# Block-diagonal v by five DMAs through DRAM, the q bias by one one-hot matmul, and new instruction orders

## The chip, the cores and the metric

The kernel runs on one core of a Trainium2 chip. The metric is the device time of one execution in microseconds (us). One execution before the change was also profiled; all rows below come from it.

## The reference

The input x is 8 sequences of 1024 rows and 256 channels, float32. Three residual sublayers follow each other: feed-forward, attention, feed-forward (the same weights in both), each on a normalised input.

```python
x = x + 0.5 * ffn(layernorm(x))
x = x + attn(layernorm(x))
x = x + 0.5 * ffn(layernorm(x))

def ffn(x):                       # x_prev is x shifted by one row in its sequence
    xr = mu_r * x + (1 - mu_r) * x_prev
    xk = mu_k * x + (1 - mu_k) * x_prev
    return sigmoid(xr @ W_r) * (square(relu(xk @ W_k)) @ W_v)

def attn(x):                      # 16 query heads of 16, 4 key/value heads
    q = x @ Wq + bq
    k = (x @ Wk + bk) @ Wc @ We
    v = (x @ Wv + bv) @ Wc @ We
    qf, kf = elu(q) + 1, elu(k) + 1
    num = sum over earlier rows s of (qf . kf_s) v_s      # causal linear attention
    den = sum over earlier rows s of (qf . kf_s) + 1e-6
    y = x + (num / den) @ Wo + bo
    return layernorm(y) * gamma + beta
```

## The kernel before

The work is cut into 32 steps. One step is 128 rows of two sequences (`p` = 0, 1). Every engine runs one loop of passes; in pass i it carries out a list of stages written by hand, `stage(work, lag)`, each for step i − lag. The lists (`body`) are the order of the engine's instructions, so an engine that waits in one stage holds up every later one. Engines are tied by semaphores alone; `after(engine, signal, k)` is the wait for step k of a signal.

The names: `f1` and `f2` are the two feed-forward sublayers, `a` is the attention between. On TensorE (PE) `layer_T` transposes a normalised tile into `bank_T`; `ffn_R`, `ffn_K` and `ffn_V` are the products with W_r, W_k and W_v into `bank_R`, `bank_K`, `bank_V`; `kv_product` and `q_product` form k, v and q in `bank_QKV`; `k_transpose`, `state_growth` and `scores` prepare the attention; `attend` multiplies the masked scores `am` with `vbd` and the query features with the running states `st`; `output_transpose` and `output_product` apply Wo into `bank_A`. On VectorE (DVE) `mix_k` and `mix_r` make `xk` and `xr`, `normalise_output` makes `den`, `rden` and `attn`, `causal_mask` makes `am`, `gate` makes `t1`. On GpSimd (POOL) `x1_sum`, `x3_sum`, `x1_and_beta` and `states` add tiles and the factors of the normalisations are computed. ScalarE (ACT) moves PSUM to SBUF with its functions. SyncE (SP) issues the DMAs.

`vbd` holds v spread block-diagonally over the four kv heads: partition j·32+s holds row s of each 32-row chunk of v, at head j alone, and zeros at the other heads. Before the change, PE spreads v over the partitions (`v_spread`, line 391: four matmuls with the 0/1 matrix `spread`), and DVE multiplies that with `vmask` into `vbd` (`block_diagonal_v`, line 737). The q bias is added by four matmuls, one for each group g (line 361). `bank_free` puts the waits that protect a PSUM bank before its next writer.

Of the kernel before, what the change touches and what calls it, by code (L numbers as in the profile page):

```python
# [10 lines left out]
P = 128  # L11
# [4 lines left out]
def macaron_program(nc, x, Wq, bq, Wk, bk, Wv, bv, Wc, We, Wo, bo, gamma, beta, W_r, W_k, W_v, mu_r, mu_k, out):  # L16
# [18 lines left out]
    with ctx:  # L35
# [47 lines left out]
        def ffn_buffers(n):  # L83
# [42 lines left out]
            "qf", "vbp", "vb", "Sp", "sp", "st", "Ap", "am", "Op", "den", "rden", "o", "oTp", "oT", "wp", "y", "ystats", "ymv",  # L126
# [18 lines left out]
        psVB = bank_A[:, 0].rearrange("q (c p n) -> q c p n", c=NC, p=2)  # L145
# [6 lines left out]
        stored = [sem("stored0"), sem("stored1")]  # L152
        consts, mask_step, const_copies = sem("consts"), sem("mask_step"), sem("const_copies")
        wT_done, wk_full, w_hi_done, w_lo_done = (sem(n) for n in ("wT_done", "wk_full", "w_hi_done", "w_lo_done"))
        setup_pe, setup_dve = sem("setup_pe"), sem("setup_dve")
# [15 lines left out]
        for dst, src in ((bq_rep, bq), (bo_rep, bo)):  # L171
            loads.append((dst[:], row(src).broadcast_to([KV, D])))
# [20 lines left out]
        def has(k):  # L193
            return 0 <= k <= LAST
# [19 lines left out]
        def _(sp_eng):  # L214
# [33 lines left out]
        def _(pe):  # L248
# [47 lines left out]
            def bank_free(k, own, *others):  # L296


                late = False
                for signal, step in others:  # L300
                    after(pe, signal, step)
                    late = late or not has(step)
                if late:
                    after(pe, own, k - 1)

# [21 lines left out]
            def ffn_R(k, f, other, other_k):  # L327
                after(pe, f.s["xr_lo"], k)
                bank_free(k, f.s["th"], (other.s["th"], k + other_k))
# [7 lines left out]
            def ffn_V(k, f, other, other_k):  # L337
                after(pe, f.s["ka_lo"], k)
                bank_free(k, f.s["t1"], (other.s["t1"], k + other_k))
# [7 lines left out]
            def kv_product(k, kT_k, S_k, O_k):  # L347
# [3 lines left out]
                bank_free(k, A["kf"], (A["kbd"], k + kT_k), (A["sp"], k + S_k), (A["o"], k + O_k))  # L351
# [228 lines left out]
        def _(dve):  # L580
# [137 lines left out]
            def k_feature(k):  # L718
                if k == 0:
                    attention_weights()  # L720
# [223 lines left out]
```

## Time and profile before

| | |
|---|---|
| median of 3 executions | 853.66 us (852.31 to 854.75) |
| the profiled execution, its own time | 857.62 us |
| its span, first to last instruction | 855.9 us |
| busy: PE, DVE, ACT, POOL | 779.2, 676.6, 407.3, 367.7 us |
| mean granted TensorE clock | 0.978 of full speed |

The profiled execution is 4 us longer than the median, and 1.7 us of it lie outside its span. A busy time is a sum over the whole span; what an engine waits for is read stage by stage.

### The profile page before, as it was taken

What the parts mean: (1) busy time and instruction counts of PE and PEld (TensorE: products, weight loads), DVE (VectorE), ACT (ScalarE), POOL (GpSimd) and SP (SyncE); (2) the same over time, 40 slices, a digit from 0 to 9 for tenths busy, and PEclk for the clock granted to TensorE, in tenths of its full rate; (3) what the DMA queues carried; (4) which work ended last, traced back from release to release, by engine and by line L of the source; (5) the groups of instructions that cost most, each with busy time, mean ns of one, the idle gap of its engine ahead of it and who ended that gap; (6) DMA issues with size and microseconds to landing.
All of it is one profiled execution on the core that took longest, in us unless ns stands there. A gap on an engine that the chain in (4) does not pass through costs nothing.

```text
span 855.9 us, 24666 instructions
## 1 busy us (share of the span) xinstructions
PE 779.2 (91%) x9727; PEld 660.0 (77%) x9727; DVE 676.6 (79%) x1532; ACT 407.3 (48%) x835; POOL 367.7 (43%) x609
## 2 busy tenths in 40 slices
PE   5599999999999999999999999999999999999885
PEld 4477888777788777788877778887777888777774
DVE  3547888888888888888888888888888888888763
ACT  3134555545445544444554444455444455545432
POOL 4224344444444344543444454344444444444322
PEclk9779999999999999999999999999999999999997
DMA  5000000000000000000000000000000000000001
GB/s 161 14 14 14 14 6 21 27 26 26 26 27 2 26 27 26 26 26 26 2 26 26 27 26 26 22 7 26 26 26 27 14 15 2 14 14 14 14 14 38
DMA packets 20850, 20.23 MB, mean 24 GB/s; under 512 B 2688, under 2 KB 20736, under 8 KB 20736
## 3 DMA queue, kind: packets, MB, share of 16 engines
q1 hardware_dynamic: 20736, 18.65, 7.1%
q8 instruction: 79, 1.29, 0.6%
q14 instruction: 35, 0.29, 0.1%
HBM read 10.26 MB, written 8.39 MB: 22 GB/s over the span
## 4 chain that ended last, share of the span: by engine, by line
PE 58%; DVE 21%; POOL 9%; issue 7%; ACT 3%; DMA 0%; POOLq 0%; DVEq 0%; ACTq 0%
PE bank_V L293 11%; PE bank_K L286 9%; PE bank_QKV L366 7%; DVE f_xk L680 7%; DVE f_xr L688 6%; PE bank_R L293 6%; PE bank_T L309 5%; PE bank_A L402 4%; PE bank_QKV L286 4%; PE bank_QKV L382 3%; PE bank_A L391 3%; POOL a_rstd L866 3%; DVE a_stats L643 3%; ACT h L477 2%; PE bank_QKV L361 2%
## 5 line engine op out<-in xcount | busy, mean ns | idle before, releaser
L286 PE MATMUL bank_K<-f_xk,wkT 128*128 128x256 f32 x512 | 129.5, 398 | 2.9 <-DVE f_xk L680 2.9
L286 PEld LDWEIGHTS bank_K<-f_xk,wkT 128*128 128x128 f32 x512 | 96.4, 198 | 18.4 <-DVE f_xk L680 3.3
L293 PE MATMUL bank_V<-wvT,f_ka_s 128*128 128x256 f32 x768 | 107.7, 290 | 1.1 <-DVE f_ka_s L701 1.0
L293 PE MATMUL bank_R<-wrT,f_xr_s 128*128 128x256 f32 x768 | 108.5, 291 | 0.0
L496 ACT ACTIVATE f_hT<-bank_T 128x512 f32<-128x512 f32 x64 | 38.4, 599 | 131.5 <-PE bank_T L309 131.5
L293 PEld LDWEIGHTS bank_V<-wvT,f_ka_s 128*128 128x128 f32 x768 | 95.4, 188 | 6.7 <-issue 5.0
L293 PEld LDWEIGHTS bank_R<-wrT,f_xr_s 128*128 128x128 f32 x768 | 97.1, 192 | 0.6 <-DVE f_xr_s L696 0.5
L680 DVE SCALAR_TENSOR_TENSOR f_xk<-f_d,muk,f_hT 128x256 f32<-128x256 f32 x128 | 86.8, 719 | 1.2
L688 DVE SCALAR_TENSOR_TENSOR f_xr<-f_d,mur,f_hT 128x256 f32<-128x256 f32 x128 | 83.8, 694 | 0.2 <-issue 0.2
L886 POOL TENSOR_TENSOR x<-x_in,f_t 128x512 f32<-128x512 f32 x32 | 46.1, 1439 | 85.0 <-DVE f_t L708 85.0
L871 POOL TENSOR_SCALAR f_negm<-f_mv 128x2 f32<-128x2 f32 x64 | 14.9, 233 | 136.0 <-DVE f_mv L647 133.4
L286 PE MATMUL bank_A<-wo_p,attnT 128*128 128x256 f32 x256 | 65.6, 400 | 0.0
L366 PE MATMUL bank_QKV<-h2T,wq_p 128*64 128x128 f32 x1024 | 64.7, 280 | 0.0
L553 ACT ACTIVATE attnT<-bank_A 128x512 f32<-128x512 f32 x32 | 19.1, 597 | 89.5 <-PE bank_A L309 89.5
L477 ACT ACTIVATE h<-x,a_nmr,a_rstd 128x256 f32<-128x256 f32 x64 | 34.9, 593 | 49.8 <-POOL a_nmr L874 49.8
L366 PEld LDWEIGHTS bank_QKV<-h2T,wq_p 128*64 128x64 f32 x1024 | 56.8, 139 | 2.3
L509 ACT ACTIVATE f_xr_s<-f_xr 128x512 fp32r<-128x512 f32 x64 | 40.4, 631 | 36.8 <-DVE f_xr L688 36.8
L871 POOL TENSOR_SCALAR a_negm<-a_mv 128x2 f32<-128x2 f32 x32 | 18.2, 568 | 92.4 <-DVE a_mv L647 92.4
L286 PEld LDWEIGHTS bank_A<-wo_p,attnT 128*128 128x128 f32 x256 | 47.1, 194 | 13.4 <-issue 8.1
L769 DVE TENSOR_TENSOR y<-bank_A,h 128x512 f32<-128x512 f32 x32 | 22.1, 691 | 43.8 <-PE bank_A L286 43.8
L752 DVE TENSOR_TENSOR am<-bank_A,causal 128x1024 f32<-128x1024 f32 x32 | 39.2, 1224 | 20.8 <-PE bank_A L402 20.8
L309 PE MATMUL bank_A<-ident,attn 128*128 128x128 f32 x128 | 20.9, 286 | 37.7 <-DVE attn L762 37.7
(135 smaller groups left out, 1725.9 us busy)
## 6 DMA issues: line engine op xcount, KB each, us to landing
x_in<-in_L_attn_x_dram SPq DMA_DIRECT2D x32, 256.0 KB, 3.0
out_dram<-x SPq DMA_DIRECT2D x32, 256.0 KB, 2.1
wk_raw<-in_L_ffn_W_k_dram SPq DMA_DIRECT2D x1, 256.0 KB, 3.4
wr_raw<-in_L_ffn_W_r_dram SPq DMA_DIRECT2D x1, 256.0 KB, 3.7
wv_raw<-in_L_ffn_W_v_dram SPq DMA_DIRECT2D x1, 256.0 KB, 4.4
wq_raw<-in_L_attn_Wq_dram SPq DMA_DIRECT2D x1, 256.0 KB, 2.9
wo_p<-in_L_attn_Wo_dram SPq DMA_DIRECT2D x8, 32.0 KB, 3.0
beta_rep<-in_L_attn_beta_dram SPq DMA_DIRECT2D x1, 128.0 KB, 3.8
```

Source lines behind the costliest of these rows:

```text
L286: last = mm(out_of, lhs_of(ci), rhs_of(ci), start=first and ci == 0, stop=ci == CI - 1, skip_group_check=not first)
L293: last = mm(out_of, lhs_of(hl, ci), rhs_of(hr, ci), start=n == 0, stop=n == len(terms) - 1)
L309: last = tr(ps[:, ci, p, :], src[:, p, ci * P:(ci + 1) * P], ident[:])
L366: last = mm(psQ[p * KV:(p + 1) * KV, g], wq_p[:, ci, g], h2T[:, k % 2, ci, p, :], start=False, stop=ci == CI - 1, skip_group_check=True)
L402: last = mm(psA[:, p, n].rearrange("q g t -> q (g t)"), kbd[p * KV:(p + 1) * KV, n].rearrange("q j s -> q (j s)"), qf[p * KV:(p + 1) * KV, ...
L477: last = activation(dst[:, p, :], src[:, p, :], ACT.Identity, bias=f.nmr[:, k % 2, p:p + 1], scale=f.rstd[:, k % 2, p:p + 1])
L496: activation(columns(f, k, 1), psT, ACT.Copy).then_inc(f.s["hT"], 1)
L509: activation(f.xr_s[:, 0], f.xr[:], ACT.Copy).then_inc(f.s["xr_hi"], 1)
L680: last = v.scalar_tensor_tensor(out=f.xk[:, ci], in0=f.d[:, ci], scalar=muk[:, ci:ci + 1], in1=columns(f, k, 0)[:, ci], op0=ALU.mult, op1= ...
L688: last = v.scalar_tensor_tensor(out=f.xr[:, ci], in0=f.d[:, ci], scalar=mur[:, ci:ci + 1], in1=columns(f, k, 0)[:, ci], op0=ALU.mult, op1= ...
L752: v.tensor_tensor(am[:].rearrange("q p c g t -> q (p c g) t"), psA.rearrange("q p c g t -> q (p c g) t"), causal[:].unsqueeze(1).broadcast ...
L886: g_.tensor_tensor(x1[:, k % 3], x_in[:, k % XR], f1.t1[:], ALU.add).then_inc(f1.s["y"], 1)
```

## The change

Five things are changed.

- `v_spread`, `block_diagonal_v` and their constants go. After `v_copy` has filled `vaug`, SP writes it to a DRAM tensor (`v_rows`, 128 rows of 544 bytes), waits until that has landed, and issues four DMAs, one for each head j, that read it into `vbd`: 32 partitions with 8 pieces of 17 floats (68 bytes) each. `attend` waits for the four (`vb_done`).
- The q bias is one matmul of 512 columns: `bq_s` holds the biases of group g in row g, and the 0/1 matrix `pick` selects that row for the columns of group g.
- The lists of stages get new orders and lags on PE, ACT, DVE and POOL; the f2 products run one or two passes later.
- Waits that other waits already imply are left out, or kept for the first or the last steps alone; `bank_free` goes.
- The load of x for step k+4 no longer waits for `x1_sum`; it stands on SP behind the DMAs of `spread_v` and the store of the pass before.

```diff
+        pick_f, pick = sb("pick_f", KV, G), sbr("pick", KV, G, P)
+        v_dram = nc.dram_tensor("v_rows", [2, P, 2, VW], F32, kind="Internal").ap()
...
             def load_ahead(k):
                 if has(k + 4):
-                    after(sp_eng, f1.s["y"], k + 4 - XR)
                     load(k + 4)
+
+            def spread_v(k):
+                if k == 0:
+                    sp_eng.wait_ge(const_copies, 1)
+                after(sp_eng, A["vaug"], k)
+                sp_eng.dma_start(v_dram[k % 2], vaug[:, k % 2].rearrange("q p j d -> q p (j d)")).then_inc(v_written, 16)
+                sp_eng.wait_ge(v_written, 16 * (k + 1))
+                for j in range(J):
+                    sp_eng.dma_start(vbd[j * C:(j + 1) * C, k % 2, :, :, j],
+                                     v_dram[k % 2, :, :, j * V1:(j + 1) * V1].rearrange("(n s) p d -> s p n d", n=NC)
+                                     ).then_inc(vb_done[k % 2], 16)
...
             def body(stage):
                 stage(load_ahead, 0)
+                stage(spread_v, 0)
                 stage(store, 5)
...
             def q_product(k, O_k):
-                after(pe, A["hT"], k)
-                bank_free(k, A["qf"], (A["o"], k + O_k))
-                for g in range(G):
-                    mm(psQ[:, g], bq_s[:, g].rearrange("q p n -> q (p n)"), sel[:], start=g == 0, stop=False,
-                       skip_group_check=True)
+                mm(bank_QKV[:, 0], bq_s[:], pick[:].rearrange("q g t -> q (g t)"), start=True, stop=False,
+                   skip_group_check=True)
...
-            def v_spread(k, A_k, OT_k):
-                after(pe, A["vaug"], k)
-                bank_free(k, A["vb"], (A["am"], k + A_k), (A["oT"], k + OT_k))
-                for n in range(NC):
-                    last = mm(psVB[:, n].rearrange("q p (j d) -> q p j d", j=J),
-                              spread[:, n].rearrange("q j s -> q (j s)"),
-                              vaug[:, k % 2, :, :, 0:HD], start=True, stop=True)
-                last.then_inc(A["vbp"], 1)
...
             def attend(k, q_k, kv_k, kT_k, S_k):
                 after(pe, A["am"], k)
                 after(pe, A["st"], k)
-                after(pe, A["vb"], k)
-                bank_free(k, A["o"], (A["qf"], k + q_k), (A["kf"], k + kv_k), (A["vaug"], k + kv_k),
-                          (A["kbd"], k + kT_k), (A["sp"], k + S_k))
+                pe.wait_ge(vb_done[k % 2], 16 * J * (k // 2 + 1))
...
             def body(stage):
+                stage(ffn_K, 1, f1, f2, -4)
+                stage(output_transpose, 3, 0)
+                stage(ffn_V, 6, f2, f1, 4)
+                stage(layer_T, 2, a, f1, 1, f2, -2)
+                stage(output_product, 3, 0)
+                stage(kv_product, 2, -1, -1, -1)
+                stage(q_product, 2, -1)
                 stage(k_transpose, 2, 0, -1, -1)
-                stage(v_spread, 2, -1, -1)
-                stage(ffn_R, 1, f1, f2, -4)
...
             def v_copy(k):
-                after(dve, A["ek"], k)
-                after(dve, A["Sp"], k - 2)
-                after(dve, A["vbp"], k - 2)
-                v.tensor_copy(vaug[:, k % 2, :, :, 0:HD],
-                              psKV[:, :, KV:].rearrange("q p (j d) -> q p j d", j=J)).then_inc(A["vaug"], 1)
-
-            def k_feature(k):
                 if k == 0:
                     attention_weights()
                 after(dve, A["ek"], k)
-                after(dve, A["kTp"], k - 1)
-                after(dve, A["Sp"], k - 1)
+                if k >= 2:
+                    dve.wait_ge(v_written, 16 * (k - 1))
+                v.tensor_copy(vaug[:, k % 2, :, :, 0:HD],
+                              psKV[:, :, KV:].rearrange("q p (j d) -> q p j d", j=J)).then_inc(A["vaug"], 1)
...
-            def block_diagonal_v(k):
-                after(dve, A["vbp"], k)
-                after(dve, A["Op"], k - 2)
-                for p in range(2):
-                    last = v.tensor_tensor(vbd[:, k % 2, p, :, :, 0:HD],
-                                           psVB[:, :, p].rearrange("q c (j d) -> q c j d", j=J),
-                                           vmask[:].unsqueeze(1).broadcast_to([P, NC, J, HD]), ALU.mult)
-                last.then_inc(A["vb"], 1)
```

The new orders at the places that matter here follow as the built programs have them, from a pass in the middle. First PE from the end of one `attend` to the output product, before the change (`bank_R<-wrT,f2_xr_s` is `ffn_R` of f2, `bank_A<-ident,attn` is `output_transpose`, `bank_T<-ident,h2` is `layer_T` of the attention):

```order
L309 MATMUL bank_T<-ident,f1_h 128x128 x4
L293 MATMUL bank_R<-wrT,f2_xr_s 128x256 x12
L309 MATMUL bank_A<-ident,attn 128x128 x4
L286 MATMUL bank_K<-f2_xk,wkT 128x256 x4
L437 MATMUL bank_A<-bo_s,sel 128x512
L286 MATMUL bank_A<-wo_p,attnT 128x256 x4
L309 MATMUL bank_T<-ident,h2 128x128 x4
L286 MATMUL bank_K<-f1_xk,wkT 128x256 x4
```

And the same stretch of PE now, beginning with the last matmuls of `attend`:

```order
L413 MATMUL bank_QKV<-st,qf 32x68 x16
L315 MATMUL bank_T<-ident,f2_h 128x128 x4
L302 MATMUL bank_K<-f1_xk,wkT 128x256 x4
L315 MATMUL bank_A<-ident,attn 128x128 x4
L309 MATMUL bank_V<-wvT,f2_ka_s 128x256 x12
L315 MATMUL bank_T<-ident,h2 128x128 x4
L425 MATMUL bank_A<-bo_s,sel 128x512
L302 MATMUL bank_A<-wo_p,attnT 128x256 x4
```

What stands between `attend` and `output_transpose` is now the transposes of f2 and `ffn_K` of f1; the transposes of `h2` moved behind `ffn_V` of f2.

Next, PE from `kv_product` to `attend`, before (`wq_p` is `q_product`, `ident,kf` is `k_transpose`, `vaug,kf` is `state_growth`, `qf,kbd` is `scores`, `vbd,am` begins `attend`):

```order
L286 MATMUL bank_QKV<-wkv,h2T 128x128 x4
L361 MATMUL bank_QKV<-sel,bq_s 128x128 x4
L366 MATMUL bank_QKV<-h2T,wq_p 64x128 x16
L293 MATMUL bank_V<-wvT,f2_ka_s 128x256 x12
L374 MATMUL bank_QKV<-ident,kf 128x128
L391 MATMUL bank_A<-vaug,spread 128x128 x4
L293 MATMUL bank_R<-wrT,f1_xr_s 128x256 x12
L382 MATMUL bank_QKV<-vaug,kf 64x68 x8
L402 MATMUL bank_A<-qf,kbd 128x128 x8
L309 MATMUL bank_T<-ident,f2_h 128x128 x4
L293 MATMUL bank_V<-wvT,f1_ka_s 128x256 x12
L417 MATMUL bank_QKV<-vbd,am 32x68 x16
```

And now:

```order
L302 MATMUL bank_QKV<-wkv,h2T 128x128 x4
L368 MATMUL bank_QKV<-pick,bq_s 128x512
L373 MATMUL bank_QKV<-h2T,wq_p 64x128 x16
L379 MATMUL bank_QKV<-ident,kf 128x128
L309 MATMUL bank_R<-wrT,f1_xr_s 128x256 x12
L315 MATMUL bank_T<-ident,f1_h 128x128 x4
L309 MATMUL bank_V<-wvT,f1_ka_s 128x256 x12
L385 MATMUL bank_QKV<-vaug,kf 64x68 x8
L394 MATMUL bank_A<-qf,kbd 128x128 x8
L309 MATMUL bank_R<-wrT,f2_xr_s 128x256 x12
L302 MATMUL bank_K<-f2_xk,wkT 128x256 x4
L407 MATMUL bank_QKV<-vbd,am 32x68 x16
```

The four matmuls with `spread` are gone, the bias is one matmul, and `ffn_R` and `ffn_K` of f2 now stand just ahead of `attend`.

Last, DVE around `normalise_output` (`den`, `rden`, `attn`), before (`f2_xk` and `f2_xr` are the mixes of f2, `a_stats` the statistics that lead to `h2`):

```order
L708 SCALAR_TENSOR_TENSOR f1_t1<-f1_th,bank_V 128x512
L680 SCALAR_TENSOR_TENSOR f2_xk<-f2_d,muk,f2_hT 128x256 x2
L688 SCALAR_TENSOR_TENSOR f2_xr<-f2_d,mur,f2_hT 128x256 x2
L757 TENSOR_SCALAR den<-bank_QKV 128x32
L759 RECIPROCAL rden<-den 128x32
L762 TENSOR_TENSOR attn<-bank_QKV,rden 128x512
L643 BN_STATS a_stats<-x1 128x6 x2
L647 BN_AGGR a_mv<-a_stats 128x2 x2
```

And now:

```order
L713 TENSOR_TENSOR am<-bank_A,causal 128x1024
L621 BN_STATS a_stats<-x1 128x6 x2
L625 BN_AGGR a_mv<-a_stats 128x2 x2
L668 TENSOR_TENSOR f2_xr_s<-f2_xr,f2_xr_s 128x512
L653 SCALAR_TENSOR_TENSOR f1_xk<-f1_d,muk,f1_hT 128x256 x2
L718 TENSOR_SCALAR den<-bank_QKV 128x32
L720 RECIPROCAL rden<-den 128x32
L722 TENSOR_TENSOR attn<-bank_QKV,rden 128x512
```

The mixes of f2 no longer stand between `gate` of f1 and `normalise_output`; they come in the next pass, behind it, and `a_stats` comes ahead of it.

## Rows read from the trace of the kernel before

**Rows 1.** Busy time of each engine in one pass in the middle, then clock, DMA.

```profile
390.00:415.07 25.07, 23.67 (x307) 20.08 (x305) 21.05 (x48) 12.60 (x27) 11.35 (x18) 1.00 0.07 23
```

**Rows 2.** Timeline of PE at the ends: start, us, instructions [idle before <-releaser].

```profile
106.43 0.49 PE L437 MATMUL bank_A<-bo_s,sel 64*128 64x512 f32 x1
...
808.87 0.50 PE L437 MATMUL bank_A<-bo_s,sel 64*128 64x512 f32 x1
...
839.90 1.11 PE L309 MATMUL bank_T<-ident,f_h 128*128 128x128 f32 x4 [6.87 <-ACT f_h L477]
```

**Rows 3.** Timeline of PE in one pass in the middle.

```profile
405.29 0.66 PE L309 MATMUL bank_A<-ident,attn 128*128 128x128 f32 x4 [1.24 <-DVE attn L762]
405.78 1.89 PE L286 MATMUL bank_K<-f_xk,wkT 128*128 128x256 f32 x8
407.60 0.49 PE L437 MATMUL bank_A<-bo_s,sel 64*128 64x512 f32 x1
408.02 1.99 PE L286 MATMUL bank_A<-wo_p,attnT 128*128 128x256 f32 x8
410.18 0.66 PE L309 MATMUL bank_T<-ident,h 128*128 128x128 f32 x4 [0.16 <-ACT h L477]
...
414.05 0.66 PE L361 MATMUL bank_QKV<-sel,bq_s 64*128 64x128 f32 x4
414.63 1.97 PE L366 MATMUL bank_QKV<-h2T,wq_p 128*64 128x128 f32 x32
416.53 1.69 PE L293 MATMUL bank_V<-wvT,f_ka_s 128*128 128x256 f32 x12
...
418.17 1.06 PE L391 MATMUL bank_A<-vaug,spread 128*128 128x128 f32 x8
418.98 1.67 PE L293 MATMUL bank_R<-wrT,f_xr_s 128*128 128x256 f32 x12
420.58 0.99 PE L382 MATMUL bank_QKV<-vaug,kf 32*64 32x68 f32 x16
...
424.60 0.68 PE L417 MATMUL bank_QKV<-vbd,am 128*32 128x68 f32 x32
...
427.04 0.66 PE L309 MATMUL bank_T<-ident,f_h 128*128 128x128 f32 x4
```

**Rows 4.** Timeline of DVE in the same pass.

```profile
400.30 1.90 DVE L680 SCALAR_TENSOR_TENSOR f_xk<-f_d,muk,f_hT 128x256 f32<-128x256 f32 x2
402.12 1.89 DVE L688 SCALAR_TENSOR_TENSOR f_xr<-f_d,mur,f_hT 128x256 f32<-128x256 f32 x2
403.94 0.18 DVE L757 TENSOR_SCALAR den<-bank_QKV 128x32 f32<-128x32 f32 x1
...
406.78 0.88 DVE L680 SCALAR_TENSOR_TENSOR f_xk<-f_d,muk,f_hT 128x256 f32<-128x256 f32 x2
414.67 0.28 DVE L715 COPY vaug<-bank_QKV 128x128 f32<-128x128 f32 x1
...
419.26 0.76 DVE L737 TENSOR_TENSOR vbd<-bank_A,vmask 128x256 f32<-128x256 f32 x2 [1.29 <-PE bank_A L391]
...
422.71 1.22 DVE L752 TENSOR_TENSOR am<-bank_A,causal 128x1024 f32<-128x1024 f32 x1 [0.65 <-PE bank_A L402]
```

**Rows 5.** Timeline of POOL in the same pass.

```profile
400.46 1.46 POOL L886 TENSOR_TENSOR x<-x_in,f_t 128x512 f32<-128x512 f32 x1 [2.63 <-DVE f_t L708]
```

**Rows 6.** The page: a DMA queue (packets, MB, share of 16 engines), issues (median us to landing).

```profile
q1 hardware_dynamic: 20736, 18.65, 7.1%
...
out_dram<-x SPq DMA_DIRECT2D x32, 256.0 KB, 2.1
...
wv_raw<-in_L_ffn_W_v_dram SPq DMA_DIRECT2D x1, 256.0 KB, 4.4
...
muk<-in_L_ffn_mu_k_dram SPq DMA_DIRECT2D x1, 1.0 KB, 3.3
```

**Rows 7.** Timeline of SP's issues near the start.

```profile
6.59 0.60 SPq L226 DMA_DIRECT2D bkc<-in_L_attn_bk_dram  x1
```

More of the change, by code:

```diff
@@ L170, in macaron_program @@
         loads.append((wq_raw[:], Wq.rearrange("(o q) c -> q o c", q=P)))
-        for dst, src in ((bq_rep, bq), (bo_rep, bo)):
-            loads.append((dst[:], row(src).broadcast_to([KV, D])))
+        loads.append((bo_rep[:], row(bo).broadcast_to([KV, D])))
+        for half in range(2):
+            for p in range(2):
+                loads.append((bq_raw[half * C:half * C + G, p].rearrange("g (j f) -> g j f", j=J),
+                              bq.rearrange("(j g f) -> g j f", j=J, g=G)))
         for dst, src in ((beta_rep, beta), (gamma_rep, gamma)):
@@ L294, in split_product @@
                 return last
[L296 to L304, printed above, removed]
             def transposes(ps, src, done):
@@ L327, in ffn_R @@
             def ffn_R(k, f, other, other_k):
-                after(pe, f.s["xr_lo"], k)
-                bank_free(k, f.s["th"], (other.s["th"], k + other_k))
+                if (f is f1 and k == 0) or (f is f2 and k >= 30):
+                    after(pe, f.s["xr_lo"], k)
+                if f is f2:
+                    after(pe, other.s["th"], k + other_k)
+                if f is f2 and k == LAST:
+                    after(pe, f.s["th"], k - 1)
                 if f is f1 and k == 0:
@@ L337, in ffn_V @@
             def ffn_V(k, f, other, other_k):
-                after(pe, f.s["ka_lo"], k)
-                bank_free(k, f.s["t1"], (other.s["t1"], k + other_k))
+                if f is f1 or (f is f2 and k >= 30):
+                    after(pe, f.s["ka_lo"], k)
                 if f is f1 and k == 0:
@@ L531, in exp_k @@
                 after(act, A["kvp"], k)
-                after(act, A["kf"], k - 1)
                 activation(ek[:], psKV[:, :, 0:KV], ACT.Exp, bias=-1.0).then_inc(A["ek"], 1)
@@ L536, in exp_q @@
                 after(act, A["qp"], k)
-                after(act, A["qf"], k - 1)
                 activation(eq[:], psQ, ACT.Exp, bias=-1.0).then_inc(A["eq"], 1)
@@ L541, in block_diagonal_k @@
                 after(act, A["kTp"], k)
-                after(act, A["Ap"], k - 1)
                 if k == 0:
@@ L699, in ka_low @@
             def ka_low(k, f):
-                after(dve, f.s["ka_hi"], k)
+                if f is f1 or (f is f2 and k >= 29):
+                    after(dve, f.s["ka_hi"], k)
                 v.tensor_tensor(f.ka_s[:, 1], f.ka[:], f.ka_s[:, 0].bitcast(F32),
@@ L854, in attention_masks @@
                     keep(kmask[q], HD - 1, [[HD, J]], -1)
+                in_turn(g_.memset(pick_f[:], 0.0))
+                for half in range(2):
+                    q = slice(half * C, (half + 1) * C)
+                    in_turn(g_.affine_select(out=pick_f[q], in_=pick_f[q], compare_op=ALU.not_equal, fill=1.0, base=0,
+                                             pattern=[[-1, G]], channel_multiplier=1))
                 in_turn(g_.memset(sel_f[:], 0.0))
```

224 lines of the change are left out of this document (94 added, 130 removed).

## The prediction

> **What bounds the kernel now.** I read the busy times stage by stage first. In a pass in the middle PE is busy for 23.67 of 25.07 us at the full clock (1.00, that is 2.4 GHz), DVE for 21.05, ACT and POOL for about half [rows 1]. So PE sets the pace, with 1.4 us a pass lost. Then the length of the kernel by its passes: the bias matmul of the output product for step 2 starts at 106.43, for step 30 at 808.87 [rows 2]; 28 passes, 25.09 each, and 32 of them make 803 of the 855.9 us. The other 53 are filling and draining. Then PE's timeline of one pass, to see where the 1.4 us are: 1.24 before the transposes of `attn`, which wait for DVE, and 0.16 before those of `h2`, which wait for ACT [rows 3]. The chain of waits runs through the same places, and DVE's timeline gives the reason: between `gate` and `normalise_output` stand the four mixes of f2, from 400.30 to 403.94; only then does `den` start, and PE's transposes follow 1.35 us later, at 405.29 [rows 3, 4].
>
> The mixes of f2 are also slow. Two mixes take 1.90 and 1.89 us there, against 0.88 for the same two of f1 [rows 4]. POOL's `x1_sum` starts at that very time, at 400.46 for 1.46 us, and its `x3_sum` stands right behind [rows 5]. The Trainium skill ("SBUF — State Buffer", section Who interferes with whom) says that a VectorE instruction with two SBUF inputs contends with a GpSimd instruction that reads SBUF, and one with at most one SBUF input, outside the two-port modes, does not. By that rule, these rows agree: a mix reads two SBUF tiles.
>
> **The change, PE.** Work that goes: the four matmuls with `spread`, 418.17 to 418.98, so 0.81 us. The q bias: four matmuls take 0.58 (414.05 to 414.63); no row has the new one, but the bias of the output product is also one float32r matmul of 512 columns from 64 rows, and takes 0.42 from start to next start (407.60 to 408.02) [rows 3]. I take 0.42, a gain of 0.16; if the one matmul costs as much as the four, the gain is 0. Everything else on PE stays, in another order.
>
> The wait for `attn`: after `attend` there are now the f2 transposes (0.41 to 0.5) and `ffn_K` (1.82, 405.78 to 407.60 [rows 3]) as cover, 2.2 us against the 1.35 that `normalise_output` needs [rows 3, 4]. This holds if DVE is free when `attend` ends. Between `scores` and the end of `attend` PE has R (1.60), K (1.82) and `attend` (2.44, 424.60 to 427.04), 5.9 us [rows 3]; DVE has four groups between, of which `causal_mask` with 1.22 is the longest [rows 4], so at most 4.9 us. So DVE is there a microsecond early, and 1.24 us go. If it came 0.9 us after the end of `attend`, the wait would begin to return.
>
> The wait for `h2`: `x1_sum` started at 400.46 and the transposes of `h2` at 410.18 [rows 3, 5], so this chain took 9.7 us, with the mixes of f2 and `normalise_output` in DVE's way. In the new order the transposes come in the next pass; between `ffn_V` of f1 and them PE has `state_growth` and `scores` (2.0, the 4.02 from 420.58 to 424.60 less a transpose 0.41 and V 1.61), R 1.60, K 1.82, `attend` 2.44, transposes 0.5, K 1.82, transposes 0.5 and V 1.6, together 12.3 us [rows 3]. It fits, so 0.16 goes.
>
> What no wait uncovers: the other PE waits (`xk`, `xr`, `ka`, `hT`, `kf`, `kbd`, `qf`, `am`, `st`), laid against the new order by the same durations, come out with 0.9 us or more to spare; the tightest is `attn` (2.2 − 1.35).
>
> A pass: 25.09 − 1.24 − 0.16 − 0.81 − 0.16 = **22.72 us**, 2.37 less.
>
> **DVE and POOL.** DVE loses the two `vbd` products, 0.76, and the 1.29 that it waits before them [rows 4]. In the new order POOL's `x3_sum` and `x1_and_beta` come to lie beside `normalise_output` (PSUM input) and the statistics (one input); that gives up to 2.0 us (twice 1.9 − 0.88) back. DVE then needs 18.3 to 20.3 us of 22.72, and does not bound the pass. At nothing, then, covered by PE's pass; were the sums beside two-input work again, 20.3.
>
> **The DMAs.** They are the added wait. Time that they have: from the end of `kv_product` to `attend` PE does the bias 0.42, q 1.90, R 1.60, then `state_growth`, `scores`, one transpose and V (4.02, 420.58 to 424.60), R 1.60 and K 1.82, together 11.36 us [rows 3]. Time that they need: `vaug` ends 0.9 us after `kv_product` (414.05 to 414.95; I take 0.7, since `kf` now comes after it) [rows 3, 4]. The write into DRAM lands 2.1 us after its issue, if it goes as a store of 256 KB does [rows 6]; I add 0.2 for the two wake-ups. SP issues one DMA each 0.6 us [rows 7], so the fourth goes out 1.8 later. A read of 256 pieces is nearest to the load of `muk`, which also has 256 separate pieces (4 bytes each) and lands after 3.3 us [rows 6]. Sum 0.7 + 2.3 + 1.8 + 3.3 = **8.1 us**, 3.3 to spare: the wait costs nothing.
>
> Bounds: with the slowest landing of the trace, 4.4 [rows 6], for both, the chain is 0.7 + 4.6 + 1.8 + 4.4 = 11.5, just uncovered. The 1024 pieces of a step are 64 for each of the 16 engines. A packet in this trace, mostly of 1 KB, takes 0.071 × 855.9 × 16 / 20736 = 47 ns [rows 6], and 64 make 3.0 us; if they drain only behind the first issue, and a landing follows, it is 0.7 + 2.3 + 0.6 + 3.0 + 3.3 = 9.9. I keep the 8.1, since `muk` is nearest in kind.
>
> Behind SP's wait for `v_written` stand four reads, the store and the next load of x. The store needs `x3_sum` of two passes ago, and x is loaded three passes ahead, so nothing waits for them. Behind PE's wait for `vb_done` stands everything on PE. `v_copy` also waits for the write of two steps before, long landed.
>
> **Waits left out** cost nothing where they had long been met; ahead of PE's instructions I find no idle time but the 1.4 us, and take 0. **The order of filling and draining:** f2's products run one or two passes later. At the start, the spreading and set-up copies go, about 2 us before the first `attend`. At the end, one more `ffn_V` comes behind the last f2 transposes, which now start at 839.90 after 6.87 us of waiting [rows 2]; the clock is low behind such a wait and matmuls cost more (the transposes 1.11 against 0.66 [rows 3]), about 2 us. I take the two as even, ± 6.
>
> **Sum:** 32 × 2.37 = 75.8 us. The profiled execution's span would be 855.9 − 75.8 = 780.1 and its own time 781.8 (857.62 before). The median of the runs shown is 0.46% below that execution, so 75.8 is worth 75.5 there: 853.66 − 75.5 = **778 us**.
>
> **Rivals.**
> - *The stall moves.* PE's 1.4 us come back elsewhere, for DVE, ACT or POOL are late at a place that my laying-out has as free (`attn` has only 0.9 to spare, and DVE, ACT and POOL wait in order). For it: the wait before `attn` came only from what DVE's list has ahead of `normalise_output`, and every list is new. Against: each of the three is idle for over 2 us of 22.72 a pass. Then only work is saved, 0.97 a pass: 853.66 − 31 = 823 us.
> - *Small pieces.* At twice the mean packet, 94 ns, 64 pieces take 6.0, the chain 0.7 + 2.3 + 0.6 + 6.0 + 3.3 = 12.9, and `attend` waits 1.5 us a pass: 778 + 48 = 826. For it: nothing in the trace moves 68-byte pieces on all engines at once. Against: the 4-byte pieces of `muk` landed in 3.3 among 256 KB loads [rows 6]. The Trainium skill ("DMA: Bandwidth & Descriptors", Specifications) speaks for it: below 512 bytes a transfer is not at line rate, since the engine reads, modifies and writes. No run here shows that yet.
> - *Slower.* The same wait decides from a chain of 11.36 + 2.37 = 13.7 us, 107 ns a piece. At four packets' time, 188 ns, the chain is 18.9, the wait 7.5 a pass, and the time 778 + 240 = 1018.
> - *The change doesn't act:* the gains are eaten by waits of about 2.4 a pass, 854 ± 2.
>
> **Numbers.** Forecast 0.68 (766 to 790), stall moves 0.14, small pieces 0.09, slower 0.06, no change 0.03. Within 0.3% is what a measurement of this kernel cannot tell from no change. Faster: 0.68 + 0.14 + 0.09 = 0.91; same 0.03; slower 0.06. Below the forecast's range I allow for shorter gaps between PE's groups now that waits are gone (0.4 a pass, 13 us): 760. Above, the range takes in the stall that moves: 825.
>
> **What would show it.** A pass of 22.7 us on PE, no idle before the transposes of `attn` and `h2`, f2's mixes at 0.88 for two, `vbd` landed 3 us ahead of `attend`, and the clock at 1.00 through the middle. Wrong would be: PE idle before `attend` behind a DMA; a piece of over 100 ns; or DVE at work on other things when `attend` ends.

## The result and the profile after

The changed kernel takes **765.16 us** (median of 4 executions, 763.99 to 768.16), against 853.11 in the same session (4 executions, 852.31 to 854.75). The ratio is 0.8972, with a 95% interval of 0.894 to 0.9005: about 88 us, or 10%, are saved. The forecast was 778 (766 to 790 for the forecast itself, 760 to 825 as the whole range). The profiled execution took 766.33, with a span of 764.6 against 855.9. Ratios are taken without executions that are over 1.5% longer than the shortest of the same kernel; below, that is one of the four with three times the reads.

First the page of the profile after: busy times, the granted TensorE clock in 40 slices, the DMA queue (packets, MB, share of 16 engines), and the issues of the store and of the new DMAs (KB each, median us to landing).

```profile
PE 727.5 (95%) x9375; PEld 620.4 (81%) x9375; DVE 582.7 (76%) x1464; ACT 403.3 (53%) x835; POOL 363.2 (48%) x610
...
PEclk9769999999999999999999999999999999999997
...
q1 hardware_dynamic: 60160, 23.06, 12.4%
...
out_dram<-x SPq DMA_DIRECT2D x32, 256.0 KB, 2.4
v_rows<-vaug SPq DMA_DIRECT2D x32, 68.0 KB, 1.6
vbd<-v_rows SPq DMA_DIRECT2D x128, 17.0 KB, 2.3
```

Then the window of one pass in the middle, which answers to [rows 1]. Its bounds are two starts of the bias matmul of the output product, at L425 now (L437 in [rows 2]).

```profile
410.18:432.23 22.05, 22.05 (x294) 18.88 (x293) 17.88 (x46) 12.51 (x26) 11.18 (x18) 1.00 0.14 32
```

A pass takes 22.05 us instead of 25.07, and PE is busy through all of it (22.05), at the full clock (1.00), so nothing but PE's own work is left on the path. DVE has 17.88 of 22.05. PE's timeline of this pass shows it group by group (start, us, instructions, idle before):

```profile
410.18 0.50 PE L425 MATMUL bank_A<-bo_s,sel 64*128 64x512 f32 x1
...
412.84 1.16 PE L302 MATMUL bank_QKV<-wkv,h2T 128*128 128x128 f32 x8
413.93 0.49 PE L368 MATMUL bank_QKV<-pick,bq_s 64*128 64x512 f32 x1
414.35 1.97 PE L373 MATMUL bank_QKV<-h2T,wq_p 128*64 128x128 f32 x32
...
421.82 1.69 PE L309 MATMUL bank_R<-wrT,f_xr_s 128*128 128x256 f32 x12
423.35 1.89 PE L302 MATMUL bank_K<-f_xk,wkT 128*128 128x256 f32 x8
425.17 0.68 PE L407 MATMUL bank_QKV<-vbd,am 128*32 128x68 f32 x32
...
427.61 0.66 PE L315 MATMUL bank_T<-ident,f_h 128*128 128x128 f32 x4
428.10 1.89 PE L302 MATMUL bank_K<-f_xk,wkT 128*128 128x256 f32 x8
429.83 0.60 PE L315 MATMUL bank_A<-ident,attn 128*128 128x128 f32 x4
430.19 1.68 PE L309 MATMUL bank_V<-wvT,f_ka_s 128*128 128x256 f32 x12
431.70 0.60 PE L315 MATMUL bank_T<-ident,h 128*128 128x128 f32 x4
432.23 0.50 PE L425 MATMUL bank_A<-bo_s,sel 64*128 64x512 f32 x1
```

Against [rows 3]: no idle time stands before the transposes of `attn` (1.24 before the change) or of `h2` (0.16); the q bias takes 0.42 from start to next start (413.93 to 414.35) instead of 0.58; the `spread` matmuls are gone. DVE's timeline answers to [rows 4]:

```profile
405.69 0.19 DVE L718 TENSOR_SCALAR den<-bank_QKV 128x32 f32<-128x32 f32 x1 [2.05 <-PE bank_QKV L413]
...
409.22 0.88 DVE L653 SCALAR_TENSOR_TENSOR f_xk<-f_d,muk,f_hT 128x256 f32<-128x256 f32 x2
410.01 0.88 DVE L660 SCALAR_TENSOR_TENSOR f_xr<-f_d,mur,f_hT 128x256 f32<-128x256 f32 x2
...
414.34 0.29 DVE L693 COPY vaug<-bank_QKV 128x128 f32<-128x128 f32 x1 [1.02 <-ACT ek L520]
```

The hand-over has turned round: DVE now stands idle for 2.05 us before `den`, until PE's `attend` ends. The two mixes of f2 (409.22 and 410.01) take 0.88 instead of 1.90. Last SP's issues of one step (one row holds the four reads), to be read with the landing times above:

```profile
414.66 0.33 SPq L243 DMA_DIRECT2D v_rows<-vaug  x1
416.26 2.53 SPq L246 DMA_DIRECT2D vbd<-v_rows  x4
418.83 0.60 SPq L252 DMA_DIRECT2D out_dram<-x  x1
```

`kv_product` ends at 413.93, and `vaug` 0.7 later. The write and its wait take 1.6 (414.66 to 416.26). The four reads go out 0.63 apart, so the last at 418.16, and its landing, 2.3 later, is at 420.5. `attend` begins at 425.17, 4.7 us after that. Not every step is like this one. In three of the 32 the reads go out 3.3 to 3.5 us behind the write, as here:

```profile
304.39 0.33 SPq L243 DMA_DIRECT2D v_rows<-vaug  x1
307.93 2.53 SPq L246 DMA_DIRECT2D vbd<-v_rows  x4
```

Even then some 2.8 us are left, and `attend` doesn't wait.

### The profile page after: what moved, and what is told of

Its sections match the earlier page's. It is cut to its first block, busy times and chain, and to the rows that moved or that the text cites. A ratio compares the mean times of both kernels' runs of the same rounds, so it can differ in the third digit from the quotient of the medians.

```text
span 764.6 us, 22158 instructions
## 1 busy us (share of the span) xinstructions
PE 727.5 (95%) x9375; PEld 620.4 (81%) x9375; DVE 582.7 (76%) x1464; ACT 403.3 (53%) x835; POOL 363.2 (48%) x610
## 3 DMA queue, kind: packets, MB, share of 16 engines
q1 hardware_dynamic: 60160, 23.06, 12.4%
## 4 chain that ended last, share of the span: by engine, by line
PE 94%; DVE 3%; ACT 1%; DMA 1%; POOL 1%; issue 0%; POOLq 0%; SPq 0%; DVEq 0%
PE bank_K L302 15%; PE bank_R L309 13%; PE bank_V L309 12%; PE bank_QKV L373 8%; PE bank_A L302 8%; PE bank_T L315 6%; PE bank_QKV L413 5%; PE bank_QKV L407 5%; PE bank_QKV L302 5%; PE bank_A L394 4%; PE bank_QKV L385 4%; PE bank_A L315 2%; PE bank_A L425 2%; PE bank_QKV L368 2%; PE bank_QKV L362 1%; PE bank_QKV L379 1%
## 5 line engine op out<-in xcount | busy, mean ns | idle before, releaser
L825 POOL TENSOR_SCALAR y_veps<-y_mv 128x2 f32<-128x2 f32 x32 | 17.9, 561 | 190.1 <-DVE y_mv L625 190.1
L844 POOL TENSOR_TENSOR x<-x_in,f_t 128x512 f32<-128x512 f32 x32 | 40.6, 1270 | 130.9 <-DVE f_t L684 130.9
L668 DVE TENSOR_TENSOR f_xr_s<-f_xr,f_xr_s 128x512 fp32r<-128x512 f32 x64 | 45.4, 709 | 23.7 <-ACT f_xr_s L492 23.7
L653 DVE SCALAR_TENSOR_TENSOR f_xk<-f_d,muk,f_hT 128x256 f32<-128x256 f32 x128 | 56.0, 479 | 0.1
L660 DVE SCALAR_TENSOR_TENSOR f_xr<-f_d,mur,f_hT 128x256 f32<-128x256 f32 x128 | 56.0, 479 | 0.0
L718 DVE TENSOR_SCALAR den<-bank_QKV 128x32 f32<-128x32 f32 x32 | 6.1, 192 | 65.0 <-PE bank_QKV L413 65.0
L648 DVE TENSOR_TENSOR f_d<-f_hT 128x512 f32<-128x512 f32 x64 | 43.5, 680 | 10.3 <-ACT f_hT L479 10.3
L684 DVE SCALAR_TENSOR_TENSOR f_t<-f_th,bank_V 128x512 f32<-128x512 f32 x64 | 43.8, 685 | 9.6 <-PE bank_V L309 9.6
L827 POOL TENSOR_TENSOR f_rstd<-f_veps,neg_half 128x2 f32<-128x2 f32 x64 | 47.9, 749 | 5.3
L464 ACT ACTIVATE f_h<-x,f_nmr,f_rstd 128x256 f32<-128x256 f32 x64 | 35.0, 594 | 24.4 <-POOL f_nmr L834 24.4
```

Source lines behind the costliest of these rows:

```text
L648: v.tensor_tensor(f.d[:], columns(f, k, 1), columns(f, k, 0), ALU.subtract).then_inc(f.s["d"], 1)
L653: last = v.scalar_tensor_tensor(out=f.xk[:, ci], in0=f.d[:, ci], scalar=muk[:, ci:ci + 1], in1=columns(f, k, 0)[:, ci], op0=ALU.mult, op1= ...
L660: last = v.scalar_tensor_tensor(out=f.xr[:, ci], in0=f.d[:, ci], scalar=mur[:, ci:ci + 1], in1=columns(f, k, 0)[:, ci], op0=ALU.mult, op1= ...
L668: v.tensor_tensor(f.xr_s[:, 1], f.xr[:], f.xr_s[:, 0].bitcast(F32), ALU.subtract).then_inc(f.s["xr_lo"], 1)
L684: v.scalar_tensor_tensor(out=f.t1[:], in0=f.th[:], scalar=1.0, in1=psV, op0=ALU.add, op1=ALU.mult).then_inc(f.s["t1"], 1)
L827: g_.tensor_tensor(rstd[:, k % 2], veps[:], neg_half[:], ALU.pow).then_inc(done, 1)
```

## The experiments

Each is the changed kernel with one edit, unless another base is named. Times are medians; ratios are to the kernel before, run in the same session. A pass is measured between two starts of the output product's bias matmul in the middle of the trace.

**The three sources of the gain.** First v is spread by PE and DVE again, within the new orders (with the wait for `x1_sum` before the load of x):

```diff
-                stage(spread_v, 0)
+                stage(v_spread, 2)          # PE, behind k_transpose
+                stage(block_diagonal_v, 2)  # DVE, behind q_feature
```

> The new orders, but v is spread again by four matmuls on PE (behind the transpose of kf) and two masks on DVE (behind q_feature), without the five DMAs. Theory (PE's work alone sets the pass, all else is covered): a pass of 22.05 + 0.81 = 22.9 us, 765 + 26 = 791 us. Rival (DVE also paid for v: its masks and the wait of scores for them show): over 23.3 a pass, above 805. Rival (PE had hidden the spreading): 22.05 and 765.

Measured: 793.16 us (790.83 to 795.07), ratio 0.9274 [0.9246, 0.9303]; the pass is 22.95 (422.02 to 444.97), 0.90 more. Then the four bias matmuls:

```diff
-                mm(bank_QKV[:, 0], bq_s[:], pick[:].rearrange("q g t -> q (g t)"), start=True, stop=False,
+                for g in range(G):
+                    mm(psQ[:, g], bq_s[:, g].rearrange("q p n -> q (p n)"), sel[:], start=g == 0, stop=False,
```

> The changed kernel with the q bias by four matmuls of 128 columns as before. Theory: 0.16 us a pass more, 22.2 us and 770 in all. Rival (one matmul of 512 columns costs as much as the four): 22.05 and 765.

Measured: 770.73 us (769.82 to 771.17), ratio 0.9012 [0.8988, 0.9036]; the pass is 22.21, 0.16 more. Both edits together leave the new orders and the left-out waits alone:

> The new orders and the waits left out, with v spread by TensorE and VectorE and with four bias matmuls, as before the change. Theory: the three gains add up, so the orders alone are worth 25.07 - 22.05 - 0.90 - 0.16 = 1.96 us a pass: a pass of 23.1 us, 797 to 800 us. Rival: the v product costs TensorE more or less in company with the four matmuls, or VectorE, now with the vbd products, becomes late and a wait returns: a pass of 23.5 us or more, over 808 us.

Measured: 802.22 us (801.08 to 803.33), ratio 0.9396 [0.9368, 0.9423]. PE's timeline of this kernel, two starts of the same matmul:

```profile
406.77 0.50 PE L426 MATMUL bank_A<-bo_s,sel 64*128 64x512 f32 x1
...
429.89 0.50 PE L426 MATMUL bank_A<-bo_s,sel 64*128 64x512 f32 x1
```

A pass of 23.12. So the orders are worth 25.07 − 23.12 = 1.95 us, and the three add up: 1.95 + 0.90 + 0.16 = 3.01 of 3.02. The median lies 2 us above the upper end of what the theory said. The pass is as forecast; 32 × 1.07 makes 34 of the 37 us by which this kernel is longer than the changed one, and the rest lies outside the full passes.

The opposite way: the kernel before with v through DRAM, in the old orders.

```diff
+                stage(spread_v, 0)
-                stage(v_spread, 2, -1, -1)
-                stage(block_diagonal_v, 2)
```

> The kernel before with one part alone: v by the five DMAs, old orders, old bias, old waits. Theory (the parts add up): 25.09 - 0.81 = 24.3 us a pass, the waits for attn and h2 still there with 1.2 and 0.2, about 827. Rival (without the two masks DVE comes earlier and the wait for attn shrinks as well): 23.1 to 23.8, 790 to 812. Rival (the DMAs are not covered in the old order): above 25 a pass, 850 or more.

Measured: 829.56 us (828.58 to 833.38), ratio 0.9709 [0.9678, 0.9741]; the pass is 24.24 (416.91 to 441.15), so v is worth 0.83 there. The wait for `attn` stays, as PE's timeline of this kernel shows:

```profile
438.83 0.66 PE L319 MATMUL bank_A<-ident,attn 128*128 128x128 f32 x4 [1.25 <-DVE attn L748]
```

**The waits that were left out**, all put back, `bank_free` included:

> The changed kernel with all the waits that were left out put back, orders and DMAs unchanged. The pass came out 0.67 us shorter than forecast. Theory (the surplus comes from PE's refilling after each stall and from which group follows which, not from the waits): 22.05 us a pass, 765 within 2. Rival (each wait on PE costs its sequencer time even when it is met): 22.4 to 22.7 a pass, 776 to 787.

Measured: 765.15 us (764.73 to 767.83), ratio 0.8961 [0.8933, 0.8988]; the pass is 22.05. Waits that are already met cost nothing that can be measured.

**What a stall costs.** In that kernel, `output_transpose` is put back right behind the f2 transposes, so that only they cover `normalise_output`:

```diff
-                stage(ffn_K, 1, f1, f2, -4)
                 stage(output_transpose, 3, 0)
+                stage(ffn_K, 1, f1, f2, -4)
```

> The changed kernel (all waits put back, for the order's sake) with output_transpose straight behind the f2 transposes, so that ffn_K of f1 no longer covers normalise_output. Theory (the cover is what took the wait away, and a stall costs its idle time and some 0.15 of refilling): idle 0.84 before the transposes of attn, as at the end of the changed kernel where that ffn_K is missing, a pass of 23.0 to 23.1, 796 to 800. Rival (only idle time counts): 22.9. Rival (DVE's new order alone took it away): 22.05 and 765.

Measured: 799.54 us (794.91 to 803.6), ratio 0.9345 [0.9311, 0.9379]; the pass is 23.11. PE's timeline of this kernel:

```profile
425.64 0.66 PE L326 MATMUL bank_T<-ident,f_h 128*128 128x128 f32 x4
427.13 0.66 PE L326 MATMUL bank_A<-ident,attn 128*128 128x128 f32 x4 [0.84 <-DVE attn L754]
427.62 1.89 PE L303 MATMUL bank_K<-f_xk,wkT 128*128 128x256 f32 x8
```

So in the new order the cover is needed: without it the wait is back. The row shows 0.84 idle, but a pass is 1.06 longer. From the f2 transposes to those of `attn` it is 1.49, of which 0.65 is not idle, where the same group takes 0.49 in the changed kernel (427.61 to 428.10): with no wait behind it, the next group starts while this one, by its row of 0.66, still runs; before a wait, that overlap of 0.16 is lost. So the stall cost 1.00. The transposes of `attn` take 0.49 instead of 0.36, but that is no part of the stall: transposes ahead of `ffn_K` take 0.49 without a wait too (the same 427.61 to 428.10). The other 0.06 is the sum of such differences between groups that stand beside others now.

**The neighbours.** PE's groups take a little more or less by what stands beside them: `ffn_K` of f1 takes 1.73 now (428.10 to 429.83), between the transposes of f2 and those of `attn`, and took 1.90 behind those of `h2`. To see whether a swap moves the pass, the transposes of f1 are put ahead of `ffn_R` of f1 (again in the kernel with all waits):

```diff
-                stage(ffn_R, 1, f1, f2, -5)
                 stage(layer_T, 0, f1, a, -2, f2, -4)
+                stage(ffn_R, 1, f1, f2, -5)
```

> The changed kernel (all waits put back) with the f1 transposes ahead of ffn_R of f1 instead of behind it: the same matmuls with other neighbours. Theory (groups cost by what follows: R 1.51 before transposes, 1.60 before V; V 1.62): 0.1 to 0.2 us a pass more, 22.2 and 769 to 772. Rival (neighbours don't matter): 22.05 and 765.

Measured: 767.61 us (766.28 to 770.42), ratio 0.8993 [0.8969, 0.9018]; the pass stays 22.05. The forecast of a longer pass was wrong, but single groups did change: `ffn_V` of f1 takes 1.52 (416.10 to 417.62) instead of 1.62 (418.19 to 419.81 in the changed kernel), and the transposes of `kf` take 0.16 (414.07 to 414.23) instead of 0.08 (416.25 to 416.33). In this swap they cancel.

**How far the DMAs are from the path.** The reads of each step are made two and three times: four or eight more DMAs of the same form, into a tile that nothing reads, ahead of the four that count. (SP's wait for the added reads of the step before is left out here.)

```diff
+                for u in range(1):      # range(2) in the second kernel
+                    for j in range(J):
+                        sp_eng.dma_start(vx[j * C:(j + 1) * C, u, :, :, j],
+                                         v_dram[k % 2, :, :, j * V1:(j + 1) * V1].rearrange("(n s) p d -> s p n d", n=NC)
+                                         ).then_inc(vx_done, 16)
```

> The changed kernel with four more reads of the same pieces into a spare tile ahead of the four, 2.5 us of issuing on SP. Theory (the last read lands 4.7 us ahead of attend): covered, 22.05 a pass and 765. Rival (the DMAs are just in time, and the pass hangs on them): 2 us or more a pass, above 820.

Measured: 766.3 us (765.86 to 768.4), ratio 0.8979 [0.8961, 0.8996]; the pass stays 22.05: covered, as expected.

> The same with eight more reads ahead, 5.0 us. Theory: 0.3 to 1.0 us beyond the 4.7 that are free, a wait of PE before attend, 22.4 to 23.0 a pass, 775 to 798. Rival (more slack than the median landing tells): 22.05, 765. Rival (the many small pieces choke the DMA engines): above 24 a pass.

Measured: 819.64 us (812.32 to 833.93), ratio 0.957 [0.952, 0.962]. The wait came, but larger than expected: 40.5 us of idle time before the 32 `attend`, 1.27 a step on the mean, in a span 46.0 longer. The landings stay at 2.2, so the pieces don't choke the engines; what took longer stands on SP. Eight reads are issued in 5.2 us, not 5.0; in 15 steps the twelve take 0.4 to 1.2 longer still; and three writes take 3.0 to 3.2 instead of 1.6. PE's timeline of this kernel shows two of those three:

```profile
332.77 0.68 PE L417 MATMUL bank_QKV<-vbd,am 128*32 128x68 f32 x32 [2.05 <-DMA vbd<-v_rows]
...
337.19 3.57 PE L312 MATMUL bank_K<-f_xk,wkT 128*128 128x256 f32 x8
...
498.89 0.68 PE L417 MATMUL bank_QKV<-vbd,am 128*32 128x68 f32 x32 [2.01 <-DMA vbd<-v_rows]
...
501.82 1.89 PE L312 MATMUL bank_K<-f_xk,wkT 128*128 128x256 f32 x8
```

Behind 2.05 us of waiting `ffn_K` takes 3.57; behind 2.01 us the same matmuls take 1.89 as ever. The windows of the same kernel around the first of the two (behind the busy times: the granted clock, the DMA share, GB/s) say why:

```profile
290.00:330.00 40.00, 39.21 (x445) 33.73 (x444) 32.90 (x84) 22.13 (x47) 17.90 (x30) 1.00 0.16 27
330.00:340.00 10.00, 7.95 (x143) 6.37 (x142) 4.65 (x14) 3.29 (x7) 5.57 (x10) 0.69 0.25 61
```

The clock fell from 2.4 to 1.2 GHz for part of the second window. From 498.89 to 506.00 it was 1.00. Taken from each `attend` to the transposes of `attn`, the clock is below 1.00 in two of the 32 steps, behind waits of 3.92 and 2.05 us.

With one more write and its wait in the same chain, the price of an exposed chain is to be seen:

```diff
+                sp_eng.dma_start(v_dram0[k % 2], vaug[:, k % 2].rearrange("q p j d -> q p (j d)")).then_inc(v_first, 16)
+                sp_eng.wait_ge(v_first, 16 * (k + 1))
```

> As the kernel with three times the reads, and one more write of v with its wait ahead of the write that counts (an added tensor, not read). Theory: the chain of DMAs is now exposed, so a write with its wait, 1.6 us to landing and some 0.5 for issue and wake-up, lengthens each pass one to one: 25.5 us a pass against about 23.4, 880 to 895 us. Rival: passes of 23.4 are set by contention of the added reads on the queue and not by the chain's length, and the time stays within 10 us of the 819.6 of that kernel.

Measured: 926.88 us (903.62 to 936.45). The executions differ by 33 us, and the profiled one is the shortest, 903.62, at a mean clock of 0.922 (the others 0.885 to 0.901). It is still 1.06 of the kernel before (852.86): both theories miss. PE's timeline and, in the second fence, the windows of this kernel:

```profile
421.86 0.68 PE L420 MATMUL bank_QKV<-vbd,am 128*32 128x68 f32 x32 [2.87 <-DMA vbd<-v_rows]
...
426.38 3.46 PE L315 MATMUL bank_K<-f_xk,wkT 128*128 128x256 f32 x8
...
714.21 0.68 PE L420 MATMUL bank_QKV<-vbd,am 128*32 128x68 f32 x32 [3.10 <-DMA vbd<-v_rows]
...
717.14 1.89 PE L315 MATMUL bank_K<-f_xk,wkT 128*128 128x256 f32 x8
```

```profile
401.53:418.99 17.46, 17.46 (x153) 14.87 (x151) 15.45 (x40) 9.65 (x22) 7.35 (x13) 1.00 0.13 17
418.99:421.86 2.87, 0.00 (x1) 0.03 (x1) 0.46 (x2) 1.32 (x3) 2.65 (x6) 1.00 0.47 84
421.86:429.68 7.82, 7.82 (x141) 6.46 (x141) 3.96 (x12) 1.57 (x3) 2.77 (x4) 0.56 0.15 47
```

The chain itself grew one to one: the idle time is 94.9 us in all, 1.70 more a step than with three times the reads, and the write costs 1.6. But the span grew by 91.3 us, 2.85 a step. Behind the wait of 2.87 us PE works at a clock of 0.56 and needs 7.82 us from `attend` to the transposes of `attn`, where the changed kernel needs 4.66 (425.17 to 429.83). That wait is paid a second time through the clock. The wait of 3.10 us at 714.21 is not: `ffn_K` takes 1.89 behind it. Over the 32 steps, in the same stretch, the clock is below 1.00 in 21: behind all ten waits of 3.13 us and more, and behind 11 of the 22 from 2.05 to 3.10. So the length of the wait alone does not tell whether the clock falls; what else does is open.

**The filling of the pipeline.** In the changed kernel `ffn_R` of step 0 waits 3.10 us for `f_xr_s`. Step 0's `mix_r` is put right behind its `mix_k` on DVE:

```diff
                 stage(mix_k, 0, f1)
+                stage(mix_r_first, 0)      # mix_r of f1, for step 0 alone
```

> Step 0's mix_r of f1 stands right behind its mix_k on VectorE; all else as after the change. Theory: the filling is 3.6 us later than before the change because ffn_R of step 0 waits 3.10 us for f_xr_s and the next groups follow late, so the head gets 1 to 3 us shorter, the passes stay 22.05, and the time is 762 to 764 us. Rival: the transposes of the attention of step 0 set the head by another chain (x1, statistics), and nothing changes: 765 us.

Measured: 767.18 us (763.95 to 768.39), ratio 0.898 [0.8947, 0.9012]: no change, and PE waits as long as before:

```profile
18.61 2.93 PE L309 MATMUL bank_R<-wrT,f_xr_s 128*128 128x256 f32 x12 [3.10 <-DVE f_xr_s L676]
...
55.55 0.68 PE L407 MATMUL bank_QKV<-vbd,am 128*32 128x68 f32 x32 [1.33 <-DVE am L721]
```

So `mix_r` alone was not what was late. The next suspect is ACT's order: it rounds W_r and W_v for the first time in `r_high` of step 0, which now stands behind `k_relu` of step 0, and this waits for `ffn_K`. So, in addition, for step 0 alone:

```diff
+                stage(r_high_first, 2)     # r_high of f1 with the weights, for step 0 alone
                 stage(k_relu, 2, f1)
                 stage(k_square, 6, f2)
```

> After the change, but for step 0 alone: ScalarE rounds W_r, W_v and xr ahead of its relu (which waits for ffn_K), and mix_r stands right behind mix_k on VectorE. Theory: ffn_R of step 0 waited 3.10 us because the rounded weights stood behind that relu, as VectorE's low parts at 16.50 to 18.30 show; now it starts behind ffn_K without a wait, the statistics of the first x1 come 2 to 3 us earlier, so does the first attend (52.55 us after the change, at the same clocks), passes stay 22.05, and the time is 762 to 764 us. Rival: a later chain of the filling (the attention weights on VectorE, whose wait is 2.48 us) sets the first attend, the idle time moves there, and the time is 765 to 767.

Measured: 762.83 us (760.18 to 764.4), ratio 0.8949 [0.8936, 0.8963]. PE's timeline, first of the changed kernel, then of this one:

```profile
18.44 2.93 PE L309 MATMUL bank_R<-wrT,f_xr_s 128*128 128x256 f32 x12 [3.10 <-DVE f_xr_s L668]
...
52.55 1.14 PE L407 MATMUL bank_QKV<-vbd,am 128*32 128x68 f32 x32 [1.33 <-DVE am L713]
```

```profile
15.28 1.93 PE L309 MATMUL bank_R<-wrT,f_xr_s 128*128 128x256 f32 x12 [0.32 <-DVE f_xr_s L685]
...
50.60 0.68 PE L407 MATMUL bank_QKV<-vbd,am 128*32 128x68 f32 x32 [1.33 <-DVE am L730]
```

The wait of `ffn_R` of step 0 shrinks from 3.10 to 0.32, and it starts 3.2 us earlier: ACT's order was the cause. Whether it would do without the earlier `mix_r` is not tried. The first `attend` comes 2.0 earlier, but that proves little: the clock while filling differs from execution to execution, and with the same wait of 3.10 the first `attend` stands at 55.55 in the kernel with `mix_r` first and at 52.55 in the changed one. The median is the lowest of all kernels here and where the theory put it; the interval of its ratio overlaps that of the changed kernel, so the gain in time is not shown.

## Why the prediction was right, and where it was off

**The bound.** PE set the pace before and sets it now. DVE does not bound the pass: it is busy for 17.88 us of 22.05, where 18.3 to 20.3 were forecast.

**The two waits.** Both went, as worked out, and no other came up in the pass, so the rival of the stall that moves falls. The cover of `attn` is 2.22 us (427.61 to 429.83) against a forecast of 2.2. The cover alone is not what is new, as PE's timeline of the kernel before shows:

```profile
401.97 0.66 PE L309 MATMUL bank_T<-ident,f_h 128*128 128x128 f32 x4
402.38 1.67 PE L293 MATMUL bank_R<-wrT,f_xr_s 128*128 128x256 f32 x12
```

`attend` ended at 401.97, and `ffn_R` covered 2.08 us from there (to 404.05); but DVE was at the mixes of f2 until 403.94. Now DVE is free 2.05 us before `attend` ends. So, by the rows, what removed the wait is DVE's new order; PE's had to keep a cover as long, and the experiment that takes this cover away has the wait again. Whether DVE's order alone would have done in PE's old order is not shown: no run has it.

The step that was mis-sized is the price of the waits: the sum took the idle rows, 1.24 + 0.16 = 1.40 a pass, and the orders alone are worth 1.95. Group by group, from start to next start, `ffn_R` of f2 with the wait for `attn` behind it has lost 1.38 (2.91 from 402.38 to 405.29, now 1.53 from 421.82 to 423.35), and the output product with the wait for `h2` behind it 0.23 (2.16 from 408.02 to 410.18, now 1.93): 1.61 where the idle rows say 1.40, since a group that a wait follows also loses its overlap with the next. The experiment with the uncovered `attn` shows the same surcharge directly (0.84 idle, 1.00 lost). The other 0.34 is in groups that have other neighbours now: `ffn_K` of f1 is 0.17 shorter, the transposes of `attn` 0.13 and those of `h2` 0.04, with small differences of both signs in the others. What sets these is open.

**v and the bias.** 0.81 was forecast for the four `spread` matmuls; 0.83 in the old orders and 0.90 in the new were measured (in the new, the transposes of `kf` also take 0.17 ahead of `spread`, 428.09 to 428.26, and 0.08 without it). The bias gave the 0.16 of the forecast.

**A pass**, then: 25.07 − 22.05 = 3.02 instead of 2.37. The time, 765.16, came out just below the 766 to 790 of the forecast itself. The whole range holds it by the allowance of 0.4 a pass, and this had the wrong reason: it was given to shorter gaps now that waits are gone, and with all of them back the pass is the same 22.05. That the range reached far enough is luck; the mechanism, waits and work that go while the DMAs stay covered, is not.

**The mixes of f2.** At 0.88 for two, as forecast. The rule of the Trainium skill ("SBUF — State Buffer", Who interferes with whom) fits the trace: POOL's `x3_sum` and `x1_and_beta` run from 404.74 to 407.23, beside `normalise_output`, which reads PSUM, and no longer beside the mixes. PE's time didn't hang on it.

**The DMAs.** In the pass shown every term was an upper bound but one: 0.7 for `vaug` (0.7 measured), 2.3 for the write (1.6), 1.8 for the issues (1.9), 3.3 for the landing (2.3); 6.5 instead of 8.1, against a cover of 11.24 (forecast 11.36). With the slowest write, 3.5, it is 8.4, above the forecast. The margin is real: four reads more are free, eight more are not. The bound by packets was too high: the queue's packets grew from 20736 to 60160 and their time from 0.071 × 16 × 855.9 = 972 to 0.124 × 16 × 764.6 = 1517 us, so an added packet took 13.8 ns, not 47 [rows 6], if those of before took as long as they had. The rule of the Trainium skill ("DMA: Bandwidth & Descriptors", Specifications), that small transfers don't reach line rate, agrees with the rate here (an added packet, 112 bytes on the mean, moves at 8 bytes a nanosecond, those of before, 899 bytes, at 19). But a small piece still takes less time than a large one, so nothing here bears out the rival's 94 ns. The mechanism of the slower rival exists: with eight more reads and a write, some 7 us of chain against 4.7 to spare, the kernel is slower than before. Its price of one to one was too low: the span grew by 2.85 a step where the idle time grew by 1.70, with the lower clock behind 21 of the 32 waits.

**Filling and draining** were taken as even, ± 6. PE's first and last `attend`, before the change and after it:

```profile
52.22 0.68 PE L417 MATMUL bank_QKV<-vbd,am 128*32 128x68 f32 x32
...
822.94 0.68 PE L417 MATMUL bank_QKV<-vbd,am 128*32 128x68 f32 x32 [0.74 <-DVE am L752]
```

```profile
731.05 0.68 PE L407 MATMUL bank_QKV<-vbd,am 128*32 128x68 f32 x32
```

The first `attend` came 0.3 later (52.55) and not 2 earlier. ACT's order at step 0 added the wait of 3.10; how much of it reaches the first `attend` is not shown, since that differs by 3 us between two kernels with this same wait (52.55 and 55.55). From the last one to the end it is 33.55 instead of 32.96. So the two ends are even within 1 us. Between the two `attend` lie 31 passes, not the 32 of the sum. They are 92.2 us shorter, and the ends 0.9 longer: 91.3 in all (31 × 3.02 would be 93.6; the first and last passes, where stages are missing, gave less).

## What to carry to other kernels

Where one engine is busy nearly all the time and waits at two places, moving independent work into the gaps returns a little more than the idle rows show, here 1.61 for 1.40, and the new neighbours can change the sum again, here by 0.34. Look at both sides of such a wait: the engine that sets the pace needs a cover, and the engine that it waits for must be free when its input comes. A round trip through DRAM is free as long as the order of the bounding engine leaves it cover; add up issues, landings and cover, and keep a margin, because single writes took twice the usual time here, and an exposed wait of over 2 us was often paid a second time by a lower clock behind it. When a list of stages is reordered for its middle, read the first pass too: one-time work that hangs on a stage moves with it.

## What the hardware showed that was not expected

- PE's clock stayed at 1.00 behind waits of 1.24 us in each pass before the change. With the DMA chain exposed it fell to 1.2 GHz behind some waits and not behind others of the same length: behind 2.05 us, not behind 2.01 with three times the reads; behind 2.87 us, not behind 3.10 with one more write, where it was below 1.00 behind 11 of 22 waits of 2.05 to 3.10 us and behind all ten longer ones. Where it fell, `ffn_K` took up to 3.57 us instead of 1.89.
- The added packets, most of them pieces of 68 bytes, cost about 14 ns each, and a DMA of 256 such pieces landed after 2.3 us, less than the 3.3 of a load of 256 pieces of 4 bytes [rows 6] and about as fast as a store of 256 KB (2.4). The write of 68 KB into DRAM landed in 1.6 on the median, but three of 32 took 3.3 to 3.5 in the changed kernel and 3.0 to 3.2 with three times the reads.
